# The causal mask of the small attentions' trial maxima, moved from TensorE products into VectorE's reduction

### What is the reference?

```python
# layer 4's attention (a3); layer 3's (a2) is the same with a null key in front
scores = jnp.einsum('bhqd,bhkd->bhqk', Q, K) / D_HEAD ** 0.5
causal = jnp.triu(jnp.full((S, S), -jnp.inf, dtype=scores.dtype), k=1)
probs = jax.nn.softmax(scores + causal, axis=-1)
out = jnp.einsum('bhqk,bhkd->bhqd', probs, V)
```

### Which lines change?

In the small attentions the mask product on diagonal tiles is left out. VectorE's reduction of those tiles becomes one operation with two inputs: the bank and the rear end of a [128, 512] float32 tile `above_wide` that is zero but for the mask in its last 128 columns. It forms -(bank + mask), writes that to a scratch tile that nobody reads, and accumulates the minimum into the same column as before. A memset of one element stands ahead of each. Two operations at the start of the stage fill `above_wide`. Tiles off the diagonal, the scores proper and the large attention keep what they had.

```diff
-        mark = s.sb(f"{tag}_mark", [1, 10])
+        mark = s.sb(f"{tag}_mark", [1, 10 + NT_ALL])
         if h.small:
+            above_wide = s.sb(f"{tag}_above_wide", [P, GRP])
+            unused = [s.sb(f"{tag}_unused{i}", [P, GRP]) for i in range(RING)]
...
-                    ins = nc.tensor.matmul(bank[:, 0:hi - lo], lhs, k[b][0:lead, 0, g, lo:hi], start=True, stop=not diag)
-                    if diag:
+                    ins = nc.tensor.matmul(bank[:, 0:hi - lo], lhs, k[b][0:lead, 0, g, lo:hi], start=True, stop=h.small or not diag)
+                    if diag and not h.small:
                         ins = nc.tensor.matmul(bank[:, t * P - lo:hi - lo], ident_b[:, :], above_b[:, :], start=False, stop=True)
...
+            if h.small:
+                nc.vector.memset(above_wide[:, 0:GRP - P], 0.0).then_inc(masks_ready, 1)
+                nc.vector.tensor_copy(above_wide[:, GRP - P:], above[:, :]).then_inc(masks_ready, 1)
+                dve.wait_ge(masks_ready, 5)
...
                     dve.wait_ge(trial, u * NT_ALL + n + 1)
+                    if h.small and (t + 1) * P <= (part + 1) * GRP:
+                        nc.vector.memset(mark[:, 10 + n:11 + n], 0.0)
+                        nc.vector.tensor_tensor_reduce(out=unused[n % RING][:, 0:hi], in0=bank[:, 0:hi], in1=above_wide[:, GRP - hi:], scale=-1.0,
+                                                       scalar=-MASKED, op0=ALU.add, op1=ALU.min, accum_out=dst).then_inc(trial_read, 1)
+                        return
                     nc.vector.tensor_reduce(out=dst, in_=bank[:, 0:hi], op=ALU.max, axis=AX.X, negate=True).then_inc(trial_read, 1)
```

### What does the profiler show before the change?

One profiled execution on the slowest core, in us unless ns is written; L12 is line 12 of the kernel. 1 busy time (PEld: TensorE's weight loads), 2 busy tenths in 40 slices (PEclk: granted clock), 3 DMA queues, 4 the chain that ended last, 5 costly groups with the idle time before them and its releaser, 6 DMA issues. The chain is left out here.

```text
span 2429.1 us, 40095 instructions
## 1 busy us (share of the span) xinstructions
PE 2004.1 (83%) x11262; PEld 1230.4 (51%) x11265; DVE 1641.7 (68%) x3280; ACT 1212.2 (50%) x2569; POOL 856.8 (35%) x723
## 2 busy tenths in 40 slices
PE   6799999639999999999953336999998579999898
PEld 3367776325666666666632223344436324443676
DVE  5879998525555555555558857676747657774798
ACT  1055555316666666666631112466665326666554
POOL 0356676116666666666530011000005200000575
PEclk9899999769999999999976666899999669999999
DMA  1066664350000000000000005001104321100564
GB/s 39 0 147 147 146 147 101 137 185 22 28 31 29 20 31 29 28 22 29 29 10 0 0 23 134 14 15 26 26 1 104 108 34 28 27 19 8 130 149 110
DMA packets 75637, 140.32 MB, mean 58 GB/s; under 512 B 11616, under 2 KB 41216, under 8 KB 68400
## 3 DMA queue, kind: packets, MB, share of 16 engines
q1 hardware_dynamic: 74848, 138.69, 22.8%
q10 hardware_dynamic: 720, 0.79, 0.1%
HBM read 107.65 MB, written 31.59 MB: 57 GB/s over the span
## 5 line engine op out<-in xcount | busy, mean ns | idle before, releaser
L1675 ACT ACTIVATE a_e_sb<-a_ps 128x512 f32<-128x512 f32 (+3 forms) x1168 | 532.8, 494 | 470.3 <-PE a_ps L1563 244.1
L1747 DVE TENSOR_REDUCE a_neg_max_sb<-a_pm 128x1 f32<-128x512 f32 (+3 forms) x1152 | 574.9, 551 | 126.1 <-PE a_pm L1524 71.0
L1469 POOL TENSOR_TENSOR a_e_lo_sb<-a_e_sb,a_e_hi_sb 128x512 fp32r<-128x512 f32 (+3 forms) x384 | 384.6, 1009 | 274.8 <-ACT a_e_hi_sb L1664 272.0
L1560 PE MATMUL a_ps<-a_q_sb,a_k_sb 97*128 97x512 bf16 (+11 forms) x1536 | 460.6, 347 | 5.7 <-ACT a_e_sb L1675 5.2
L1522 PE MATMUL a_pm<-a_k_sb,a_q_sb 96*128 96x512 bf16 (+7 forms) x1152 | 380.2, 364 | 35.4 <-DMA a_k_sb<-a_k_parts 22.4
L989 POOL TENSOR_TENSOR e_hidden_sb<-e_prod_sb,e_share_sb 128x512 f32<-128x512 f32 x224 | 336.9, 1524 | 158.2 <-DVE e_prod_sb L953 134.6
L1560 PEld LDWEIGHTS a_ps<-a_q_sb,a_k_sb 97*128 97x128 bf16 (+2 forms) x1536 | 204.9, 144 | 164.5 <-ACT a_e_sb L1675 109.3
L962 DVE TENSOR_TENSOR e_hid_lo_sb<-e_hidden_sb,e_hid_hi_sb 128x512 fp32r<-128x512 f32 x224 | 268.3, 1200 | 0.2
L915 ACT ACTIVATE e_silu_sb<-e_pg 128x512 f32<-128x512 f32 x224 | 134.2, 599 | 198.4 <-PE e_pu L845 198.3
L1522 PEld LDWEIGHTS a_pm<-a_k_sb,a_q_sb 96*128 96x128 bf16 (+1 forms) x1152 | 147.7, 131 | 123.1 <-DVE a_neg_max_sb L1747 62.9
L1481 POOL COPY a_vv_sb<-a_v_sb 128x288 f32 (+1 forms) x16 | 7.2, 456 | 549.4 <-PE a_po L1591 480.1
(11 more groups left out here) (302 smaller groups left out, 3378.1 us busy)
## 6 DMA issues: line engine op xcount, KB each, us to landing
e_share_sb<-e_shares SPq DMA_DIRECT2D x112, 512.0 KB, 6.3
a_v_rows<-a_v_hi_sb SPq DMA_DIRECT2D x2, 4160.0 KB, 18.9
a_v_low_rows<-a_v_lo_sb SPq DMA_DIRECT2D x2, 4160.0 KB, 28.0
a_vv_sb<-a_v_rows SPq DMA_DIRECT2D x32, 260.0 KB, 2.7
a_vlo_sb<-a_v_low_rows SPq DMA_DIRECT2D x32, 260.0 KB, 2.9
e_gu_sb<-in_e_w SPq DMA_DIRECT2D x56, 128.0 KB, 5.3
a_q_parts<-a_q_part_sb SPq DMA_DIRECT2D x24, 256.0 KB, 3.4
a_q_sb<-a_q_parts SPq DMA_DIRECT2D x64, 96.0 KB, 2.8
```

The lines of the kernel that those rows point to most:

```text
L1469: nc.gpsimd.tensor_tensor(e_lo[n % E_RING][:, lo:], e[n % E_RING][:, 0, lo:], e_hi[n % E_RING][:, lo:].bitcast(F32), ALU.subtract).then_in ...
L1560: ins = nc.tensor.matmul(bank[:, lo - first:], k[b][0:terms[m], m, g, t * P:(t + 1) * P], q[b][0:terms[m], m, half, g, lo - first:], start ...
L1675: nc.scalar.activation(e[st % E_RING][:, g, lo:], ps[n % RING][:, lo:], ACT.Exp, scale=scale).then_inc(exp_done, 1)
L1747: nc.vector.tensor_reduce(out=dst, in_=bank[:, 0:hi], op=ALU.max, axis=AX.X, negate=True).then_inc(trial_read, 1)
```

### What were the times without the change?

| what | us |
| --- | --- |
| time, median of 3 runs | 2427.3 (2422.11 to 2429.37) |
| the profiled execution's time | 2430.93 |
| its span | 2429.1 |
| PE / DVE / ACT / POOL busy in the span | 2004.1 / 1641.7 / 1212.2 / 856.8 |

### What happened to the run time?

Change in run time: -0.26%.

The changed kernel takes 2419.55 us (median of 20 runs, 2414.34 to 2423.94) against 2426.91 us for the kernel before (20 runs, 2421.61 to 2432.57). The ratio is 0.9974, with a 95% interval of 0.9965 to 0.9982: 7 us faster, where 6 us slower was forecast. Single runs of one kernel spread over 10 us, and those of the kernel before lie in two groups (seven at 2421.6 to 2423.3 us, thirteen at 2426.4 to 2432.6), so the stages are compared inside the profiles and the whole by the medians.

The account below looks back on a forecast made before the run. The prediction took TensorE to set the interleaved units' pace, with VectorE's banks holding it back: 7 us saved in units, 13 us lost in heads, 6 us slower, 2433 us; 8 times in 10 between 2404 and 2468.

Parts of the forecast that it names:

- The sum: Whole kernel: 7 us saved in the 14 interleaved units, 13 us added in the two heads, 6 us slower, 2433 us.
- TensorE sets the pace: Interleaved units: TensorE busy 254.0 of 264 us in the third layer, 246.4 of 258 in the fourth; VectorE 182.4 and 184.1.
- The forecast's units of 37.7 and 36.9 us: Length of one interleaved unit in the third and fourth layer before the change; VectorE's work in it about 26 us.
- The products are worth 0.06 us each, 1.9 us a unit: Interleaved units: removing 32 mask products gives TensorE back about 1.9 us a unit, 27 us in 14, without new waits.
- The new operation costs VectorE 0.2 us more per diagonal tile: VectorE, 32 diagonal tiles a unit: accumulating operation probably cannot overlap like the reduction; 0.2 us more each, 6.4 us a unit.
- The forecast's rival: New operation overlaps, only the memset is added: units keep 27 us, heads lose 4, 2404 us; faster by over 0.3%: 0.31.
- VectorE then gives most of the gain back through the banks, and 0.5 us a unit is left: Interleaved units: VectorE works about 32.5 of 35.8 us, TensorE often waits for three banks; 0.5 us saved per unit, 7 in all.
- The heads grow by 6.4 us each: Two heads, where VectorE was said to work without a break: each 6.4 us longer, 13 us together.

### Why was the prediction wrong?

The forecast was 2433 us, slower by 6; the kernel became faster by 7, to 2419.55 us. The main cause of the measured gain is that TensorE sets the pace of the interleaved units and lost 32 products in each, while VectorE's new operation costs next to nothing there: an ordinary unit went from 36.85 to 36.0 us in the third layer and from 33.5 to 32.65 in the fourth. With the mask left out on both engines, an ordinary unit still took 35.9 to 36.0 and 32.5 to 32.6 us. The sum had the units win 7 us and the heads lose 13; measured, the units won 3.65 (5.65 won in the third layer, 2.0 lost in the fourth) and the heads won 1.0.

**TensorE sets the pace: right, but not for the whole unit.** The units became shorter as soon as the products were gone, by half of what the products took. The forecast's units of 37.7 and 36.9 us were too long: its stretches began at 1541 and 1978 us, and the first units' results came at 1549.5 and 1999.4; between results a unit took 36.85 and 33.5.

**The products are worth 0.06 us each, 1.9 us a unit: about twice too high.** That is the distance between two starts in a stretch without a wait. With the mask nowhere, and so with no new work on VectorE, a unit gained 0.9 us, 0.03 us per product, and the 14 units 12.3 us instead of the 27 in the sum; the kernel took 2410.2 us, 16.6 less by the medians. Most of the rest went, by its size, into waits for a bank: weight loads of trials waited for VectorE 4.6 us per two units instead of 3.1, with VectorE's old reductions. So half of the expected gain had never been there. The likely reason is that the three banks tie TensorE to VectorE within each burst of trials, even though VectorE is busy only 70 to 75% of a unit; no run with more banks tests it.

**The new operation costs VectorE 0.2 us more per diagonal tile: this step failed, and it turned the sign.** In the two heads it was to cost 13 us. The parts were seen rightly (the operation as long as the reduction, a memset of 59 ns, a closing step, recorded with 83 ns), but they overlap their neighbours. In the third layer's head, 16 such tiles in a row took 7.11 us; with plain reductions 16 took 6.94, so the difference is 0.01 us per tile. In the second half of the head, where VectorE does not wait, 16 such tiles mixed with 16 others took 16.44 us against 16.03, 0.03 us per tile. With the new operation and the old products together, ordinary units grew by 0.05 to 0.1 us. The forecast's rival, that the new operation overlaps as the old one does, was nearer here, with 0.06 us a tile; its 2404 us was out of reach because the products were worth half and the fourth layer stopped.

**VectorE then gives most of the gain back through the banks, and 0.5 us a unit is left: near in size, by luck.** 0.85 us were left, and for another reason: the loss was there before VectorE had any more to do.

**The heads grow by 6.4 us each: wrong.** They shrank by 0.8 and 0.2 us. TensorE runs in the third layer's at the lower clock (0.50 on average), and there, before the change, VectorE stood 0.17 us at a time waiting for a mask product; VectorE was not working without a break in the first half of the head, only in the second.

**What no step had: VectorE's longer loop.** In the fourth layer VectorE stopped for 2.1 us at both turns of its loop, TensorE ran out of banks, and its clock dropped to 0.50 for up to 7 us. The layer's seven units took 235.2 us, where they took 227.0 with the mask nowhere: 8 us, the layer's whole gain and 2 us more. The kernel before with nothing added but two one-element memsets per diagonal tile had the same stops, and took 7.0 us more than without (2433.7 us). Moving the third layer's loop by 28 instructions gave that layer such stops too (257.35 instead of 250.95 us), with 7 packets on an instruction queue where there had been none. In the changed kernel's fourth layer the same queue carried 7 packets in 120 us, and in the kernel before none. So the cause is the fetching of VectorE's program at the turn of the loop. The Trainium skill, page "Runtime: NRT & Kernel Launch", section "Instruction fetch mechanics", says that a taken branch whose target has left the instruction window has to fetch it before execution goes on; the traces agree, with stops of 2.04 to 2.50 us.

Two things stay open. Which places in the program are free of the stop was not found: moving the fourth layer's loop by 28 instructions changed nothing there. And the change in the third layer alone, whose profile has no stop in the fourth, took 2424.0 us with an interval that overlaps the change's, so that no median shows how much the whole kernel would gain without the stops; its two layers together were 7.2 us shorter than before, those of the change 4.7.

### What carries over to other kernels?

Price a removed product by what the engine would do next: where it hands its work over in a small ring of banks, part of the time (here half) may only move into other waits, and a run that drops the work on both sides shows the ceiling. Count instructions as well as microseconds when work moves into a loop: here small instructions that hid in time made the engine fetch its program again at each turn. A stop of 2.0 to 2.5 us cost its unit 2.2 to 2.5 us where the clock stayed up, and 3.2 to 5.9 where it fell behind the stop. Look for idle time put down to "issue" that stands where the program branches back, and for packets on the instruction queues that repeat with each turn.

### What was not expected of the hardware?

A two-input operation with an accumulator, a one-element memset and the read of the accumulator follow each other on VectorE at the rate of a plain reduction, to 0.01 to 0.03 us. At 512 columns the three are recorded with 686, 59 and 83 ns, yet in the third layer's head the next operation starts 0.62 us after such a one (at 1504.54 and 1505.16), and 0.61 us after a plain reduction (at 1523.42 and 1524.03).

The stop at the turn of a loop depends on where the loop stands: 367 instructions without one, the same 367 with one (2.49 and 2.50 us) 28 places further on. A stop is not always followed by the lower clock: with the memsets alone the first stop, 2.29 us, left it at 1.00, and the second, 2.14 us, was followed by 4 us at 0.58 on average. The first stops with both masks (2.46 us) and with the fourth layer's loop moved (2.04 us) left it at 1.00 too.
